# Order of the sync engine's transfers around the cross-attention of a decoder layer: down weights, maxima and x parts

### What is the reference?

```python
# x, ctx: (16, 256, 512) f32
x = layernorm(x + attn(x))             # 16 heads, l2-normed q, k, v, squared relu scores, gates, out projection
x = layernorm(x + gamma * xattn(x, ctx))
x = layernorm(x + ffn(x))              # 4-bit weights, groups of 128: silu(gate) * up, down, RMS norm

def xattn(q, k, v):                    # per batch; k = v = ctx; 8 heads over the rows, dq = 32
    qk = einsum('bhdq,bhdl->bhql', qh, kh) * dq ** -0.5
    sm = softmax(qk, axis=-1)
    return einsum('bhql,bhdl->bhdq', sm, vh)

def dequant(packed, scales):           # down_packed: (512, 176) i32, eight nibbles a word
    return LUT[nibbles(packed)] * repeat(scales, 128)     # -> (512, 1408)
```

### What does the change do?

SP loads the packed down weights and their scales as soon as the attention phase has added its last residual, ahead of the row of maxima of the second unit's first half; before, it did so after the stacks of all four units and after x1 was ready. The row of maxima of the second unit's second half goes ahead of the fourth unit's stacks. The x parts of the third and fourth unit lie in the region of ctx (which is free once ctx is transposed and split), no longer in the region where the value sums and the widened inverses of the first unit go; so ScalarE no longer waits for the stacks of the first units before it writes those parts, nor for the fourth unit's stacks before it widens the first unit's inverses.

```diff
-    x_parts = [mem.view("scores", [P, 2, 2, L], F16, at=12288)] * 2 + [mem.view("x_parts", [P, 2, 2, L], F16)] * 2
+    x_parts = [mem.view("scores", [P, 2, 2, L], F16, at=12288)] * 2 + [mem.view("ctx", [P, 2, 2, L], F16)] * 2
...
         def x_high(u):
             act.wait_ge(before.s_x1, u + 1)
             if u >= 2:
-                for pair in range(HU // 2):
-                    act.wait_ge(s_stkx[u - 2][pair], STACKED)
+                act.wait_ge(s_ctr, UNITS)
+                act.wait_ge(s_clo, UNITS)
             nc.scalar.activation(x_parts[u][:, u % 2, HI, :], x_unit(u), ACT.Copy).then_inc(s_xhi, 1)
...
                     act.wait_ge(s_ri, u + 1)
                     after(act, s_inv, u)
-                    if u == 0:
-
-                        for n in range(HU // 2):
-                            act.wait_ge(s_stkx[UNITS - 1][n], STACKED)
                     nc.scalar.activation(wide, inverse[:].unsqueeze(3).broadcast_to([P, LT, HU, DQ]),
                                          ACT.Copy).then_inc(s_wide, 1)
...
             stack_x(1)
             maxima_row(0, 0)
             maxima_row(0, 1)
+            sp.wait_ge(attention.s_z, attention.z_all)
+            fw.load_down(sp)
             maxima_row(1, 0)
             stack_x(2)
+            maxima_row(1, 1)
             stack_x(3)
-            maxima_row(1, 1)
-            sp.wait_ge(attention.s_x1, UNITS)
-            fw.load_down(sp)
             for u in range(2, UNITS):
                 maxima_row(u, 0)
                 maxima_row(u, 1)
```

### What did one profiled run look like?

How to read it: one execution, slowest core, us unless ns; L and a number is a source line. 1 busy time by engine, 2 the same in 40 slices (tenths; PEclk the granted TensorE clock), 3 DMA queues, 4 the chain that set the end, 5 groups by cost and what they waited for, 6 DMA issues and landing times.

```text
span 454.2 us, 7211 instructions; the slowest of 8 cores (447.5 to 454.2 us)
## 1 busy us (share of the span) xinstructions
PE 401.9 (88%) x2388; PEld 216.6 (48%) x2388; DVE 360.6 (79%) x740; ACT 280.3 (62%) x609; POOL 232.4 (51%) x265
## 2 busy tenths in 40 slices
PE   1999999999899799999996789868988999999782
PEld 1454654545465355554663333322444556656440
DVE  1589799888888877875899879907999687877994
ACT  2575987584686564737272258535768797657551
POOL 9335353544534344445444046423756896557762
PEclk9999999999999999999999999988999999999997
DMA  8960432543605212105001000160000000000001
GB/s 194 309 161 1 104 95 61 149 116 71 160 19 170 61 46 80 27 0 128 1 12 51 9 0 14 52 181 17 2 0 0 2 0 1 3 0 1 24 26 46
DMA packets 15665, 27.18 MB, mean 60 GB/s; under 512 B 2824, under 2 KB 7304, under 8 KB 15500
## 3 DMA queue, kind: packets, MB, share of 16 engines
q1 hardware_dynamic: 15628, 26.72, 21.7%
HBM read 22.50 MB, written 1.05 MB: 52 GB/s over the span
## 4 chain that ended last, share of the span: by engine, by line
PE 42%; DVE 29%; ACT 9%; issue 6%; POOL 5%; DMA 4%; SPq 4%; POOLq 0%; ACTq 0%; DVEq 0%
PE bank L367 13%; PE bank L450 6%; PE bank L342 4%; PE bank L415 3%; PE bank L1832 3%; SPq L1368 3%; DVE r_w L770 3%; PE bank L1447 2%; DVE c_mx L1630 2%; DMA r_out<-in_down_packed 2%; DMA xs<-in_x 2%; PE bank L1845 2%; PE bank L1403 2%; POOL a_rno L717 2%; DVE r_wo L770 1%
## 5 line engine op out<-in xcount | busy, mean ns | idle before, releaser
L367 PE MATMUL bank<-r_w,r_x_parts 128*128 128x512 f16 x504 | 115.9, 379 | 2.2 <-DVE r_w L770 2.2
L717 POOL TENSOR_TENSOR a_rno<-a_ssq,a_neg_half 128x8 f32<-128x8 f32 (+1 forms) x32 | 48.1, 1504 | 67.1 <-DVE a_ssq L796 66.7
L367 PEld LDWEIGHTS bank<-r_w,r_x_parts 128*128 128x128 f16 x504 | 47.4, 98 | 54.8 <-DVE r_w L770 3.2
L1600 POOL TENSOR_TENSOR r_v<-r_scores,r_v 128x512 f16<-128x512 f32 x32 | 39.3, 1232 | 54.7 <-ACT r_scores L1523 54.4
L1630 DVE TENSOR_REDUCE c_mx<-bank 128x1 f32<-128x512 f32 x64 | 42.8, 681 | 11.5 <-PE bank L1403 11.3
L1832 PE MATMUL bank<-r_ctx,r_w 128*128 128x256 f16 x352 | 45.7, 272 | 6.4 <-DVE r_wo L2016 4.9
L450 PE MATMUL bank<-r_wo,r_out_t 128*128 128x512 f16 x192 | 43.8, 379 | 1.5 <-DVE r_out_t L787 1.4
L1523 ACT ACTIVATE r_scores<-bank 128x512 f32<-128x512 f32 x64 | 37.9, 597 | 10.0 <-PE bank L1424 9.7
L1832 PEld LDWEIGHTS bank<-r_ctx,r_w 128*128 128x128 f16 x352 | 32.6, 98 | 23.4 <-issue 11.4
L770 DVE SCALAR_TENSOR_TENSOR r_w<-r_stage,r_w 128x256 f16<-128x256 f32 (+1 forms) x56 | 31.3, 614 | 8.8 <-ACT r_w L553 8.7
L724 POOL TENSOR_TENSOR a_ari<-a_ass,a_neg_half 128x4 f32<-128x4 f32 x16 | 19.4, 1215 | 29.6 <-DVE a_ass L823 29.6
(11 more groups left out here) (179 smaller groups left out, 865.0 us busy)
## 6 DMA issues: line engine op xcount, KB each, us to landing
r_stage<-in_w_qg SPq DMA_DIRECT2D x14, 384.0 KB, 4.2
r_stage<-in_w_kv SPq DMA_DIRECT2D x14, 384.0 KB, 4.7
r_stage<-in_w_o SPq DMA_DIRECT2D x16, 256.0 KB, 2.9
r_stacks<-r_ctx SPq DMA_DIRECT2D x48, 32.0 KB, 1.9
r_stage<-in_gate_up_packed SPq DMA_DIRECT2D x2, 704.0 KB, 8.6
r_wo<-in_down_scales SPq DMA_DIRECT2D x1, 1408.0 KB, 13.0
xs<-in_x SPq DMA_DIRECT2D x2, 512.0 KB, 11.4
r_ctx<-in_ctx SPq DMA_DIRECT2D x4, 256.0 KB, 5.9
```

The lines of the kernel that those rows point to most:

```text
L367: ins = nc.tensor.matmul(pp[t][:], xT[a][:, kt, b * T + t * P:b * T + (t + 1) * P], w[k % 2][:, c, kt, kind * 512:(kind + 1) * 512], start ...
L717: nc.gpsimd.tensor_tensor(r, ssq[:, j, 0:heads], neg_half[:, 0:heads], ALU.pow).then_inc(s_pow, 1)
L1600: nc.gpsimd.tensor_tensor(w_lo[:, n % W_RING, :], wgt[:, h % 2, lt, :], w_hi[:, n % W_RING, :], ALU.subtract).then_inc(s_wlo, 1)
```

### How long did it take before?

| what | value |
|---|---|
| time, median of 3 | 457.69 us (457.57 to 457.83) |
| the profiled execution: time, span of its slowest core | 455.97 us, 454.2 us |
| spans of the eight cores | 447.5 to 454.2 us |
| busy share PE, DVE, ACT, POOL | 88%, 79%, 62%, 51% |
| chain that ended last | PE 42%, DVE 29%, ACT 9%, issue 6%, POOL 5%, DMA 4%, SPq 4% |
| lines of the chain on SP and the DMA | SPq L1368 3%, DMA r_out<-in_down_packed 2% |
| from 290 to 300 us, and from 300 to 310 us: DVE busy | 4.61 us, 3.21 us |
| the same stretches: PE busy, granted clock | 6.55 us at 0.96, 6.42 us at 0.84 |
| from 320 to 330 us: PE busy, DVE busy | 9.26 us, 10.00 us |

### What did the forecast say?

The order of SP's transfers holds the kernel twice: 3.45 + 6.18 = 9.6 us off the chain, less some 1.5 for shared queues, plus about 1 for TensorE's clock, gives 448.7 us, range 445.8 to 452.0.

### What happened to the run time?

Faster: a run takes 1.4% less time than it did.

The changed kernel takes 451.36 us (median of 5) against 457.83 us beside it (median of 5): the ratio is 0.986, 95% interval 0.9832 to 0.9889, so 1.4% or about 6.5 us faster; the interval excludes both no change and a gain of 2%. The ratio is of executions in the chip's faster state alone, which one of the five of the kernel before, at 470.95 us, was not in. The forecast was 448.7 us, 445.8 to 452.0.

The account below looks back on a forecast made before the run.

Parts of the forecast that it names:

- The sum of 9.6 us for the two waits, and 1 us for the clock: TensorE's 3.45 us before tile [rows 1, 2] and VectorE's 6.18 us for packed down weights vanish; TensorE's clock adds about 1.
- The cost of the early load: Second unit's first-half row, issued at 279.80 us, and first stacks share queues with the scales' tail; TensorE may lose 1 to 2 us.
- The way in which the time could have ended on the other side: 2 MB of weights delay small transfers past 285 us; third unit's scores start late, fourth stacks add a wait: 459 us; slower 0.03.
- the packed weights there over 15 us before VectorE wanted them: Down weights, issued from 269.85 us, land by about 285 us, over 15 us before VectorE wants them.
- the gain reached the end: Behind the change both engines are nearly full, so the gain should reach the kernel's end: 448.7 us.

### Why was the prediction right in its direction and too large in its gain?

**The main cause of the gain.** SP issues in order, and in the kernel before it sent the row of maxima of the second unit's second half behind 24 stacking transfers (TensorE idle 3.45 us) and the down weights behind that row (VectorE idle 6.18 us on the slowest core, core 6). The change removes both. Where nothing else is lost, a core ends at 444.2 us, where the slowest of before ended at 454.2 us. The slowest core of the changed kernel does lose something else: it idles 3.39 us for the row of the unit's first half, which now sits in the queue behind the scales of the down weights and comes late, and ends at 449.6 us. So on the core that counts the wait for the packed weights is gone, and one pause for a row of maxima has taken the place of another. That is why the gain was 6.5 us and not the 9.0 us forecast. With only the row of the second half put back behind the fourth unit's stacks the kernel took 451.9 us against 451.36 us, the same within the intervals. With the load put back late the kernel took 460.53 us against 451.36 us changed, so the early load is what the gain cannot do without; and with the x parts back in their old region it took 458.24 us, so the new order pays only because ScalarE's widening of the first unit's inverses no longer waits for the last stacks.

**The sum of 9.6 us for the two waits, and 1 us for the clock: right in total, other in its parts.** The profiled slowest core of before ended at 454.2 us and cores without a new wait at 444.2 us: 10.0 us, against 10.6 forecast (10.2 us counted from the issue of the unit's first row, at 279.80 and at 279.95 us). That the total came so near is in part luck. The forecast took each idle time as it stood, and from one core: VectorE waited 6.18 us for the packed weights on the slowest core, 4.0 to 4.3 us on three, 1.9 and 2.1 us on two, and not at all on two. With the load late and the rest changed, a tile that had started at 303.72 us started at 299.05 us, 4.7 us for the row of maxima where 3.45 was put down (the idle time was followed by a stretch at the lower clock, granted 0.50 from 300 to 302 us; counted from that issue it is 5.2 us). ScalarE's widening of the first unit's inverses waited 3.43 us for the last stacks at the same place, a wait that the sum did not have and that the moved region took away. That leaves about 5.0 to 5.3 us for the packed weights, less than the 6.18 us that VectorE idled: TensorE was two tiles ahead and lost 3.58 us of it, and then some more at the lower clock (0.50 from 310 to 312 us). This split is worked out from one core of each run.

**The cost of the early load: the step that failed.** The forecast saw that the 2 KB row issued at 279.80 us would share the queues with the tail of the scales and put 1 to 2 us on it, without working them out. Its own terms gave more: it had the weights in by about 285 us, and the tile that needs this row ran at 282.13 us on the same core of the kernel before. A row held back until 285 us costs some 2.9 us of idle time by that, before any price for the clock.

```profile
282.13 0.38 PE L1424 MATMUL bank<-r_qk,r_stacks 97*128 97x512 f16 x1
```

It cost 5.4 us, the distance between the slowest core (449.6 us) and those that met the row in time (444.2 us); on the two other late cores it cost 4.3 and 4.5 us.

Three things made it larger than forecast. First, on the late cores the row waited for the whole rest: on the slowest the scales landed at 285.2 us and the row at 285.35 us, 5.77 us after its issue, where one with less ahead of it lands within 2.34 us. Second, TensorE's 3.39 us of idle time was followed by matmuls of 0.61 to 0.63 us where they take 0.38, from 285.4 to 290.7 us: the granted clock of the stretch from 280 to 290 us was 0.75, part of it at the lower of its two levels (1.2 instead of 2.4 GHz), and one tile with three value matmuls took 2.36 us instead of 1.3. Third, the metric takes the slowest of eight cores. The row was late on three (3.0, 3.0 and 3.4 us of idle time, 448.5 to 449.6 us); on two more it was late by 0.4 and 0.6 us, and on one by 1.5 us with the clock still at 1.00, and these ended at 444.2 to 444.6 us all the same. They did not get the pause for nothing: the core with 1.5 us had issued its row first of all, at 279.06 us. From the issue of the row to the end it took 164.1 and 164.2 us on the cores that did not idle, 164.5, 164.7 and 165.1 us after pauses of 0.4, 0.6 and 1.5 us, and 168.1, 168.3 and 170.0 us after those of 3.0, 3.0 and 3.4 us. So the short pauses cost at most about what they lasted, and the three with the lower clock behind them cost more, by this count 4.0 to 5.8 us. The forecast of 1 to 2 us was no worse than what a typical core met and wrong for the one that counts.

That this row is the cause was shown by taking the cost away: with the scales split so that 640 KB of 1408 came later, the kernel took 446.77 us, its slowest core ended at 444.4 us, and no core waited for the row.

In the Trainium skill, the page DMA: Bandwidth & Descriptors, section Queues, rings and completion order, says that SP owns one row of rings, one ring on each of the 16 DMA engines, and that each engine consumes its descriptors in ring order. The rule is one of each engine and not of the whole queue. The traces agree with it as far as they go, since they do not show which engines carried the row: on the slowest core the row was there 0.15 us behind the scales, and its tile ran 0.1 to 0.2 us behind them on five of the eight cores, while on the other three it ran 1.2 to 1.7 us before the last part of the scales had landed. So a small transfer can be as late as the large one ahead of it, and need not be.

**The way in which the time could have ended on the other side** was the small transfers held back until after 285 us, with 459 us. Its first step came true on core 4 for the row of maxima (285.35 us), and not for the stacks of the third unit: no core's TensorE idled over 0.45 us for those, nor did any wait for the later stacks of the fourth. The kernel was faster, because the pause of 3.39 us took the place of one of the old two and did not come on top of both. That the late rows do not add up was seen directly: with the row of the second half put back behind the stacks the kernel took 451.9 us, the three cores that were late at the first row idled 0 to 0.5 us at the second, and the other five 3.2 to 3.7 us.

**Two steps that held.** The forecast had the packed weights there over 15 us before VectorE wanted them. It came to them at 297.2 to 297.7 us on the cores in time and at 302.71 us on the slowest (issued there at 269.67 us), without a wait on any; the scales, the last part, had landed at least 13 us before that on every core. And the gain reached the end, as forecast: from the first transposed tile of the third unit to the end it was 138.4 to 138.6 us on all eight cores, before and after, late or not.

What stays open: why the same transfer of scales takes 11.4 us on one core and 14.1 us on another. The three late cores are those with the longest (13.7, 13.7 and 14.1 us; the others 11.4 to 12.9 us). The eight cores read the same weights at the same time; no run tried them apart. Open too is whether the row would have come in time on a queue of its own with the whole scales loading, since no run moved it there, and what decides whether a pause is followed by the lower clock.

### What carries over to other kernels?

Ahead of moving a large load earlier, look for the small transfers that the same queue carries in the next 14 us, and ask what they cost the slowest core, not the median one, with the clock behind a pause included: a large transfer can be cut so that its tail is not in front of them (here 640 of 1408 KB moved, 4.6 us gained). A queue that issues in order is best read as a list of deadlines, and a wait that guards a shared buffer is part of it: the new order alone, without the buffer moved, gained nothing. Where two waits lie close together on the path, expect the second to shrink when the first one grows (after 3.10 us at the first row, 0.19 us were left at the second).

### What did the runs show of the hardware?

A 2 KB transfer took 5.77 us to land 8.5 us behind a 1408 KB one on the same queue, and at most 2.34 us behind a 768 KB one. Behind the same 1408 KB it took at most 2.44 us on another core, and was there 1.7 us before the last part of the large transfer. Landing times of one program differ over the cores: 11.4 to 14.1 us for the scales in the changed kernel, and with the load late VectorE waited 8.0 us for the packed weights on one core and 14.4 us on another. In the changed kernel an idle time of TensorE of 1.5 us left the granted clock at 1.00, while those of 3.0 to 3.4 us were followed by 0.84, 0.86 and 0.75 from 280 to 290 us, so that 3.4 us of waiting cost 5.4 us of time (5.8 us counted from the issue of the row). The length of the pause does not decide this alone: with the second row behind the stacks pauses of 2.55 and 2.61 us were followed by 0.83, and in the kernel before two cores idled 3.12 and 3.44 us for the row and kept 1.00 from 290 to 310 us. One of these two, core 4, with its next transposed tile at the full rate:

```profile
297.30 0.39 PE L1424 MATMUL bank<-r_qk,r_stacks 97*128 97x512 f16 x1 [3.44 <-DMA r_qk<-c_m]
...
299.59 0.38 PE L1424 MATMUL bank<-r_qk,r_stacks 97*128 97x512 f16 x1
```

These two ended at 447.5 us, though VectorE waited 2.1 and 1.9 us for the packed weights there; two others, with pauses of 3.40 and 3.13 us, no such wait and granted clocks of 0.77 and 0.80 from 290 to 300 us, ended at 449.2 and 449.5 us.
